# Weighing row tiles in odd steps of the head loop, with four low parts of the output stage on VectorE

## What was changed

Row tiles are weighed seven steps after their fill instead of six, and that in TensorE's list right behind the second half of the step's scores instead of at the end of the step. VectorE scales the weighed row eight steps later instead of seven, and at the head of the step. Two stores of finished heads stand one step later. In the output stage the low parts of tiles 0 to 3 are made by VectorE instead of GpSimd; ScalarE's normalisation is issued in two halves with the high part as a third piece, VectorE's low part of it comes one or two steps later, and TensorE's first four aggregation groups stand two steps later.

```diff
-TO_EXP, TO_HI, TO_LOW, TO_TURN_HI, TO_TURN_LO, TO_WEIGH, TO_KEEP = 1, 2, 3, 3, 4, 6, 7
+TO_EXP, TO_HI, TO_LOW, TO_TURN_HI, TO_TURN_LO, TO_WEIGH, TO_KEEP = 1, 2, 3, 3, 4, 7, 8
...
-                    if s == 14 and h < H - 1:
+                    if s == 15 and h < H - 1:
                         store_head(h, 0)
-                    if s == 6 and h >= 1:
+                    if s == 7 and h >= 1:
                         store_head(h - 1, 1)
...
-                    for k in splits_at(s) if h == H - 1 else ():
+                    for k in splits_at(s) if h == H - 1 and s >= OUT_STEP + OUT_BUFS - OUT_AHEAD else ():
                         pool.wait_ge(o_hi_ready, k + 1)
...
-                    if s in (22, 26, 30):
-                        normalise((s - 22) // 4)
+                    if s in (22, 23, 26, 27, 30, 31):
+                        normalise((s - 22) // 4, (s - 22) % 4)
+                    if s in (24, 28, 32):
+                        high_g((s - 24) // 4)
...
                 v.tensor_copy(o_parts(k)[:, 0:HK], kept(k)).then_inc(o_hi_ready, 1)
+                if k < OUT_BUFS:
+                    dve.wait_ge(o_hi_ready, k + 1)
+                    v.tensor_tensor(o_parts(k)[:, HK:2 * HK], kept(k), o_parts(k)[:, 0:HK],
+                                    ALU.subtract).then_inc(o_lo_dve, 1)
...
-                if s in (23, 27, 31):
-                    low_g((s - 23) // 4)
+                if s in (25, 29, 32):
+                    low_g((s - 24) // 4)
...
+                    for r in rows_at(n, TO_KEEP):
+                        keep_row(r)
                     for one in jobs[0:1]:
                         drain(*one)
                     if 1 <= s <= ST and not pool_step(s - 1):
                         low(n - 1)
                     elif s == 0 and h >= 1:
                         low(n - 1)
-                    for r in rows_at(n, TO_KEEP):
-                        keep_row(r)
...
-                pe.wait_ge(o_lo_pool, k + 1)
+                if k < OUT_BUFS:
+                    pe.wait_ge(o_lo_dve, k + 1)
+                else:
+                    pe.wait_ge(o_lo_pool, k - OUT_BUFS + 1)
...
-            IN_LOOP = {24: (0, 0), 25: (1, 0), 28: (0, 1), 29: (1, 1)}
+            IN_LOOP = {26: (0, 0), 27: (1, 0), 30: (0, 1), 31: (1, 1)}
...
                     if s < ST:
                         scores(h, s, 1)
+                    for r in rows_at(n, TO_WEIGH):
+                        weigh_row(r)
                     if last_one and out_index(s) is not None:
                         transpose_heads(out_index(s))
...
-                    for r in rows_at(n, TO_WEIGH):
-                        weigh_row(r)
                     for one in jobs[2:]:
                         fill(*one)
```

More of the change, by code:

```diff
@@ L382, in adj_preln_kernel @@
         o_hi_ready = sem("o_hi_ready")
+        o_lo_dve = sem("o_lo_dve")
         o_lo_pool = sem("o_lo_pool")
@@ L599, in _ @@
             for n in range(NB):
-                pool.wait_ge(g_norm, n + 1)
+                pool.wait_ge(g_norm, 2 * n + 2)
                 b = GROUPS[n]
@@ L679, in block_roots, with normalise @@
                 a.activation(root[:, cols], ve[:, cols], ACT.Sqrt).then_inc(root_ready, 1)
-            def normalise(n):
+            def normalise(n, half):
                 act.wait_ge(rstd_ready, 3 + n)
@@ L685, in normalise @@
                     act.wait_ge(g_ready, n - 1)
-                for u in range(TB):
+                for u in range(half * TB // 2, (half + 1) * TB // 2):
                     k = GROUPS[n] * TB + u
@@ L690, in normalise, with high_g @@
                 last.then_inc(g_norm, 1)
-                act.wait_ge(g_norm, n + 1)
-                act.wait_ge(o_lo_pool, 2 * n + 2)
+            def high_g(n):
+                act.wait_ge(g_norm, 2 * n + 2)
+                if n < 2:
+                    act.wait_ge(o_lo_dve, 2 * n + 2)
+                else:
+                    act.wait_ge(o_lo_pool, 2 * n + 2 - OUT_BUFS)
                 a.activation(g_split[:, n * TB:(n + 1) * TB, 0, :],
@@ L724, in _ @@
                         act.wait_ge(lo_pool, H * ST // 2)
-                    if s in (22, 26, 30):
-                        normalise((s - 22) // 4)
+                    if s in (22, 23, 26, 27, 30, 31):
+                        normalise((s - 22) // 4, (s - 22) % 4)
+                    if s in (24, 28, 32):
+                        high_g((s - 24) // 4)
             block_roots(3)
-            normalise(3)
+            for half in range(2):
+                normalise(3, half)
+            high_g(3)
             for q in range(NB):
```

## What the kernel has to compute

```python
h = relu(layernorm(x))
q, k, v = h @ Wq[hd], h @ Wk[hd], h @ Wv[hd]              # per head hd
s = q @ k.T / 8 + 0.01 * eye - 1e16 * (1 - max(adj, eye))
x = x + sum(softmax(s[hd]) @ v[hd] @ Wo[hd] for hd in range(8))
h = relu(layernorm(x))
dis = (adj.sum(1) + 1e-8) ** -0.5
x = x + (dis[:, None] * adj * dis[None, :] @ h) @ W.T + b
```

## Where the time went without the edit

| | before |
|---|---|
| median of 3 runs | 851.53 us |
| profiled execution: time, span | 843.64 us, 841.9 us |
| TensorE busy, weight loads | 733.7 us (87%), 471.4 us |
| VectorE / ScalarE / GpSimd busy | 650.2 / 592.1 / 505.7 us |
| exponential of a step (L706), mean | 1018 ns |
| high part of a step (L710), mean | 1059 ns |
| one half of a row tile's low part (L553), mean | 2156 ns |
| mean granted TensorE clock | 0.98 |

### Profiler output for the unedited kernel

How to read it: one execution, slowest core, us unless ns; L and a number is a source line. 1 busy time by engine, 2 the same in 40 slices (tenths; PEclk the granted TensorE clock), 3 DMA queues, 4 the chain that set the end, 5 groups by cost and what they waited for, 6 DMA issues and landing times.

```text
span 841.9 us, 22588 instructions
## 1 busy us (share of the span) xinstructions
PE 733.7 (87%) x9492; PEld 471.4 (56%) x9572; DVE 650.2 (77%) x1212; ACT 592.1 (70%) x558; POOL 505.7 (60%) x275
## 2 busy tenths in 40 slices
PE   2568799989998999899889988998899888679898
PEld 2334366546655665566556655665565565566455
DVE  7897887798779788978897789878977697565702
ACT  5877777768776887678768867886888888544310
POOL 1202876687658766876686678676866778733200
PEclk9879999999999999999999999999999999899999
DMA  9997889969996999699979978997999999973002
GB/s 279 388 423 285 187 175 187 194 155 183 188 207 136 181 212 199 130 203 202 173 163 188 207 147 172 205 196 151 186 217 208 198 250 213 188 137 71 1 26 76
DMA packets 332197, 157.59 MB, mean 187 GB/s; under 512 B 308288, under 2 KB 317376, under 8 KB 330048
## 3 DMA queue, kind: packets, MB, share of 16 engines
q1 hardware_dynamic: 332096, 156.14, 87.6%
HBM read 70.65 MB, written 14.16 MB: 101 GB/s over the span
## 4 chain that ended last, share of the span: by engine, by line
PE 40%; DVE 16%; POOL 13%; ACT 9%; DMA 9%; issue 8%; another core or an unknown queue 2%; SPq 1%; DVEq 0%; POOLq 0%; ACTq 0%
POOL work L553 7%; DMA work<-work 5%; DMA masks<-mask_rows 3%; PE aux_ps L1313 3%; PE aux_ps L1171 3%; DVE junk L869 3%; PE aux_ps L1160 3%; DVE work L1058 3%; PE aux_ps L1175 3%; POOL work L590 3%; PE scores_ps L1244 3%; DVE work L886 3%; PE aux_ps L1141 3%; PE scores_ps L1245 2%
## 5 line engine op out<-in xcount | busy, mean ns | idle before, releaser
L553 POOL TENSOR_TENSOR work<-work 128x1024 f16<-128x1024 f32 x128 | 273.4, 2156 | 13.8 <-DMA work<-work 12.3
L590 POOL TENSOR_TENSOR work<-work 128x1024 f16<-128x1024 f32 x64 | 146.2, 2284 | 159.8 <-ACT work L710 154.9
L706 ACT ACTIVATE work<-scores_ps 128x1024 f32<-128x1024 f32 x128 | 130.3, 1018 | 128.7 <-PE scores_ps L1246 93.4
L869 DVE CUSTOM_DVE_ANT_0 junk<-aux_ps,masks 128x1024 bf16<-128x1024 f32 x120 | 146.0, 1219 | 39.9 <-DMA masks<-mask_rows 20.0
L886 DVE CUSTOM_DVE_ANT_0 work<-aux_ps,masks 128x1024 f32<-128x1024 f32 x128 | 156.0, 1219 | 20.5 <-PE aux_ps L1175 10.3
L710 ACT ACTIVATE work<-work 128x1024 f16<-128x1024 f32 x128 | 135.5, 1059 | 12.1 <-PE acc_ps L1271 0.4
L1267 PE MATMUL acc_ps<-values,work 128*128 128x65 f16 x1024 | 120.6, 193 | 8.0 <-DVE work L1058 7.6
L634 ACT ACTIVATE work<-work,row_shift 128x2048 f32<-128x2048 f32 x64 | 127.3, 1989 | 0.0
L643 ACT ACTIVATE work<-work 128x2048 f16<-128x2048 f32 x64 | 121.4, 1896 | 0.0
L1271 PE MATMUL acc_ps<-values,work 128*128 128x65 f16 x1024 | 120.9, 196 | 0.0
L1267 PEld LDWEIGHTS acc_ps<-values,work 128*128 128x128 f16 x1024 | 97.7, 99 | 40.9 <-DVE work L1058 12.4
(11 more groups left out here) (168 smaller groups left out, 1435.1 us busy)
## 6 DMA issues: line engine op xcount, KB each, us to landing
masks<-mask_rows SPq DMA_DIRECT2D x83, 512.0 KB, 4.5
work<-in_adj_dram SPq DMA_DIRECT2D x16, 1024.0 KB, 9.5
mask_rows<-packs SPq DMA_DIRECT2D x9, 512.0 KB, 6.5
mask_rows<-masks SPq DMA_DIRECT2D x7, 512.0 KB, 6.0
heads_kept<-head_out SPq DMA_DIRECT2D x28, 128.0 KB, 4.4
work<-work SPq DMA_TRANSPOSE x192, 4.6
work<-in_x_dram SPq DMA_DIRECT2D x4, 512.0 KB, 5.5
packs<-in_x_dram SPq DMA_DIRECT2D x4, 512.0 KB, 4.4
```

The costliest lines, as they stand in the source:

```text
L553: g_.tensor_tensor(row_lo_sb[:, cols], row_prob(r)[:, cols], row_hi_sb(r)[:, cols], ALU.subtract).then_inc(row_lo, 1)
L590: g_.tensor_tensor(prob_lo(n), prob(s), prob_hi(n), ALU.subtract).then_inc(lo_pool, 1)
L706: a.activation(prob(s), scores_flat, ACT.Exp).then_inc(exp_done, 1)
L869: v.tensor_tensor_reduce(out=junk[:, n % 2, :], in0=aux_flat(n), in1=rows[:, half * HALF:(half + 1) * HALF], scale=1.0, scalar=-3e38, op0= ...
```

## Expected

The prediction took TensorE to bound the head loop, busy 91.6 of 100 us. From 851.5 us it took 12 for the head loop and 6 for the output stage, giving 833.5; it predicted 834 us, 8 in 10 between 817 and 849.

## On the chip

The edit cost 1.4% of the run time.

The change made the kernel slower: 863.31 us (median of 4 runs, 860.01 to 864.47) against 850.20 us for the kernel before (also of 4 by now), a ratio of 1.0144 (95% interval 1.0079 to 1.0210). The forecast was 834 us.

A forecast was written before the change was run, and what follows sets the result against it.

The forecast's parts named there:

- The change can only win TensorE's idle time: Head loop: no matmul is removed, so only TensorE's idle time, 40 to 45 us over some 550 us, can be won.
- 12 us in the head loop, since the exponential is covered: Head loop: weighing in odd steps covers ScalarE's exponential, about 0.55 us per pair, up to 35 us; 12 us taken.
- 6 us in the output stage: End of the loop: TensorE's waits of 7.58 and 3.41 us shrink with four low parts on VectorE; 6 us taken.
- The way to the other side that the forecast named: Weighing ahead of the step's own: late transposes stall the scores' pipeline; at 0.4 us per pair more than won, 860 us.

## Review

### Why the prediction was wrong

**The main cause.** The later weighing frees a buffer later. A row's turned high part lies in one of two buffers, and the transpose into it may start only when the row two before has been weighed. That wait stands in the one in-order list that issues all transposes and mask loads. A row's high part is turned three steps after its fill, and rows are filled two steps apart; so with the weighing seven steps after the fill, behind the scores of an odd step, it falls into the very step in which the next-but-one row's transpose is due, where at six steps it came one step earlier. The list stood there for 141.3 us instead of 35.9, and mask loads and transposes came late. With a third buffer, and nothing of TensorE's list altered, the hold was 3.6 us and the changed kernel took 842.1 us instead of 863.3, while the kernel before with the same buffer took 845.0.

**Where the time went in a head.** The time from one step's exponential to the next one's, in us, worked out from ScalarE's records as means of heads 1 to 6, at the steps where the kernels differ most:

| step of the head | 0 | 2 | 4 | 10 | 12 | 5 | 7 | 11 | 14 | 15 | all 16 |
|---|---|---|---|---|---|---|---|---|---|---|---|
| before | 7.23 | 5.55 | 4.96 | 7.05 | 4.79 | 5.32 | 4.07 | 4.07 | 4.67 | 4.58 | 82.0 |
| changed | 5.93 | 4.71 | 3.88 | 6.25 | 4.01 | 7.43 | 5.04 | 5.69 | 5.77 | 5.50 | 84.5 |
| changed, third buffer | 5.94 | 4.71 | 3.88 | 6.15 | 3.88 | 7.02 | 5.07 | 4.92 | 4.23 | 5.07 | 81.4 |
| changed, weighing at the head of the odd step | 7.43 | 5.50 | 4.95 | 7.05 | 4.33 | 5.86 | 4.07 | 4.07 | 4.67 | 5.33 | 81.9 |

The first five columns got shorter, by 4.8 us a head: these even steps no longer hold the weighing, 1.46 us of TensorE's work, so they do not show by themselves that an exponential is covered. The next five got longer by more; four of them are odd steps, which now hold it. With the third buffer step 14 is short again, and steps 11 and 15 get back about half of what they had lost. Step 5 gets back a fifth and step 7 nothing, so a part of the new waits belongs to the new order of the work: at step 5 VectorE is busy with the copies of a projection, TensorE's wait for it in head 1 was 1.62 us and is 2.36, and in the changed kernel half clock follows it. With the weighing at the head of the odd step (847.1 us) most steps are near what they were before the change. The loss also has irregular parts: heads 5 and 6 (counted from 0) take 87.1 and 88.4 us, where 81.7 and 82.6 stood, with single steps of 9.0 and 9.3 us.

**"The change can only win TensorE's idle time."** This was the step that failed. The forecast read TensorE as the bound, since it is busy 92 of 100 us, and put at nothing what a reordering of its work delays elsewhere. TensorE's idle time in the loop went from 51.3 to 61.9 us, and with the released buffer no longer waited for the loss was gone. The forecast asked what each step of TensorE costs, and never which transfer waits for the weighing to end: the list of the queue's own waits named that hold before the change, with 35.9 us.

**"12 us in the head loop, since the exponential is covered."** The forecast saw TensorE wait about 0.55 us per pair of steps for ScalarE's exponential, up to 35 us in 64 pairs, and took 12. This price was wrong too. It was read from one pair at 693 to 697 us, in the last head, whose odd steps by then have no maximum fills any more. In the list of TensorE's waits in the loop of the kernel before (75 to 713 us; us in total, times, longest us) the exponential, L706, stands far down:

```profile
PE aux_ps L1171 <- DVE cmax L869: 20.1, 12, 3.9
PE acc_ps L1267 <- DVE work L1058: 7.6, 8, 1.6
PE aux_ps L1160 <- DVE row_max L886: 7.5, 14, 0.6
...
PE scores_ps L1244 <- ACT work L706: 1.3, 4, 0.5
```

That is 1.3 us in four waits, all of them in the last head; the seven heads before it have none. Of the 51.3 us that TensorE idles in the loop, the list puts 45.2 down to VectorE. With the hold taken away, the whole change is worth 2.9 us against its control; where these come from is not shown.

**"6 us in the output stage."** Nothing: with that part of the change alone the kernel took 847.1 us, ratio 0.9990 (0.9957 to 1.0022). The forecast set a wait of TensorE of 7.58 us beside four low parts that take GpSimd 4.49. But TensorE went on at 722.68, when the first of the four, begun at 721.48, was done; until then GpSimd was at the low parts of row tiles, which it had begun after 1.35 us of waiting for a transpose:

```profile
716.54 4.98 POOL L553 TENSOR_TENSOR work<-work 128x1024 f16<-128x1024 f32 x2 [1.35 <-DMA work<-work]
```

That wait did go, but others came: behind the last exponential TensorE idles 20.9 of 128.4 us before and 20.4 of 128.6 after. In the timeline of the changed kernel (start us, us, line, operation), TensorE, and then VectorE and GpSimd:

```profile
734.62 0.62 PE L1310 MATMUL aux_ps<-id,masks 128*128 128x128 f16 x8 [1.15 <-DVE masks L986]
741.08 0.21 PE L1226 MATMUL acc_ps<-values,work 128*128 128x64 f16 x1 [5.09 <-DVE masks L920]
```

```profile
734.48 0.42 DVE L983 CAST masks<-hT 128x512 f16<-128x512 f32 x1
734.94 0.69 DVE L986 TENSOR_TENSOR masks<-hT,masks 128x512 f16<-128x512 f32 x1
735.54 2.35 DVE L983 CAST masks<-hT 128x512 f16<-128x512 f32 x1
737.93 2.49 DVE L986 TENSOR_TENSOR masks<-hT,masks 128x512 f16<-128x512 f32 x1
...
740.53 0.28 DVE L920 TENSOR_SCALAR masks<-acc_ps,row_rec 128x64 f32<-128x64 f32 x1
```

```profile
734.95 4.92 POOL L554 TENSOR_TENSOR work<-work 128x1024 f16<-128x1024 f32 x2 [1.40 <-DMA work<-work]
```

The first heads are transposed after 1.15 us of waiting. But the next weighing needs the weighed row before it scaled out of its bank (L920), and that stands in VectorE's list behind the low parts (L986) it was given. TensorE waits 5.09 us for it. With the output stage's part alone, the weighed row scaled as before, this wait is not there; TensorE then idles 18.3 us of the last 129.5, but is busy 111.2 us instead of 107.5 (mean clock 0.95 instead of 0.96). What took back the shorter waiting there is not shown.

**The way to the other side that the forecast named**, late transposes at which the weighing stalls TensorE, with 860 us, came near in time by luck and missed in mechanism. Its sum does not hold either: 0.4 us a pair over 64 pairs is 25.6 us, which gives 860 only on top of the forecast's 834, and not where it is lost beyond what is won. The list of waits has none of TensorE for a transpose at the weighing in the changed kernel, only 8.3 us for VectorE there, and these in the output stage. By the lists of waits, late transfers reach TensorE through VectorE (masks) and through GpSimd (the buffer of the low part).

**What stays open.** The share of TensorE's half clock (1.2 instead of 2.4 GHz) was not isolated. In the profiled executions the loop has 41.0 us at half clock after the change and 3.4 before, and 58.0 with the weighing last in the odd step (896.1 us); but the changed kernel with the third buffer (842.1 us) still has 23.9, and with the masks' waits taken away both kernels had 23.9, at 846.2 and 844.6 us, so some of it costs little. How the 21 us that the third buffer gives back divide between late masks and late transposes also stays open: with the loads put ahead of the transposes the waits only changed sides, 2.4 us for masks and 63.8 for transposes, at 860.05 us.

### What to carry to other kernels

Before work is moved to another place in a busy engine's list, look up what its end releases, not only what it waits for: here the weighing freed a buffer, and a list that issues all transfers in order stood waiting for that. The queue's own waits belong to the profile of such a change, and where they name the work that is to be moved, another buffer is a remedy to try. A wait seen at one place of a loop is a price for the whole loop only if the list of waits has it as often: here one pair of steps suggested up to 35 us, and the list had 1.3.

### What the runs showed of the hardware

Two operations of VectorE were held while GpSimd ran. In the rows above, a cast that took 0.42 us a moment before took 2.35, and a subtraction of 0.69 us took 2.49, both within the 4.92 us of GpSimd's two subtractions (734.95 to 739.87) or at its end. The Trainium skill states this in "SBUF — State Buffer", section "SBUF: two separate sides": the port pair that VectorE and GpSimd share is an exclusive lock, held for the whole instruction, against a VectorE operation in a two-port mode or one with two inputs in SBUF. The trace agrees for the subtraction, which has two such inputs, and would for the cast, whose mode no run here shows: the cast ends at 737.89, near the middle of GpSimd's two instructions, and the subtraction at 740.42, just behind their end.

TensorE at half clock shows in its records: of the same fill the matmul's record is 0.38 us long at full clock and 0.63 us in the stretch of 0.60, and the distance from one to the next goes from 0.22 to 0.43 us. In head 1 that stretch came right behind a wait of 2.36 us, where the kernel before, with 1.62 us of waiting at the same place, kept its full clock. The length of a single wait did not decide it: with the third buffer the wait at this step was 2.18 us in head 5 and a stretch of 0.62 came behind it, while after 2.15 us in head 4, and after 2.31 us in the last head of the kernel before (669 to 679 us), the clock stayed at 1.00.
